# Values in pairs, full-width turns of the maxima, v on 128 rows, and the maxima's rows sent from ScalarE's queue

### Which function is being tuned?

```python
def reference(x, scharr, W_dq, W_uq, W_dkv, W_uk, W_uv, W_o, weight):   # x: (16, 3, 256, 256)
    gray = einsum('bchw,c->bhw', x, (0.2989, 0.587, 0.114))
    edges = conv3x3(gray, scharr, padding='SAME')             # two filters
    h = abs(edges).sum(axis=1) / 2                            # (16, 256, 256)

    n = layernorm(h)                                          # over the last axis
    c_q, c_kv = n @ W_dq, n @ W_dkv                           # 256 -> 64
    Q, K, V = c_q @ W_uq, c_kv @ W_uk, c_kv @ W_uv            # 64 -> 16 heads of 16
    scores = einsum('bqhd,bkhd->bhqk', Q, K) / sqrt(16)
    attn = softmax(where(causal, scores, -inf))
    h = h + einsum('bhqk,bkhd->bqhd', attn, V).reshape(16, 256, 256) @ W_o

    return h + layernorm(h) @ sign(weight).T
```

### Which lines change?

The maxima's parts stand in a 128-column tile (`top_parts`, zero beyond the 24 columns in use), so their turn is a 128 x 128 transpose and not a 128 x 24 one. The matrix for v gets 64 zero rows, and v is computed from all 128 rows of `c_t`. The values of two groups of heads are computed one after the other into the two halves of bank 6, and one VectorE transpose of 128 x 512 turns both; there are two such pairs per image and not four single groups. The filters of image `i+3` move from the fourth segment to the third, right behind a pair of values, and their absolute values on ScalarE move with them. The DMA of the maxima's rows is issued by ScalarE right after its copy, and no longer by SyncE.

```diff
@@ -135,7 +135,7 @@
...
 top_rest = sb("top_rest", [P, T, HALF])
-top_parts = sb("top_parts", [P, T, PARTS, HALF], BF16)
+top_parts = sb("top_parts", [P, T, P], BF16)
 top_rows = sb("top_rows", [PARTS * HALF, S], BF16)
@@ -162,7 +162,7 @@
...
 ps_mt = bank[:, 5, :].bitcast(BF16)
-ps_o = bank[:, 6, 0:S]
+ps_o = bank[:, 6, :].rearrange("p (x s) -> p x s", x=2)
 ps_yt = bank[:, 6, :].rearrange("p (c s) -> p c s", c=T)
@@ -312,11 +312,6 @@
...
-    def load_max_rows(n, hf):
-        need(sp, mt_copied, 2 * n + hf + 1)
-        sp.dma_start(q_st[KQ:KM, n % 2, hf * HALF:(hf + 1) * HALF, :],
-                     top_rows[:, :]).then_inc(row_in[hf], 16)
-
     def store_z(n):
@@ -362,15 +357,11 @@
...
             load_outputs()
-        if live(i - 1):
-            load_max_rows(i - 1, 1)
         if live(i + 1):
...
             store_z(i - 3)
-        if live(i):
-            load_max_rows(i, 0)
         if live(i + 4):
@@ -400,7 +391,7 @@
...
     def draw_masks():
-        pool.wait_ge(cleared, 6)
+        pool.wait_ge(cleared, 8)
         for m in (ident, ident_bf):
@@ -442,18 +433,19 @@
...
     def cut_max(n, hf):
         k = 2 * n + hf + 1
+        cuts = top_parts[:, :, 0:PARTS * HALF].rearrange("p t (c h) -> p t c h", c=PARTS)
         half = top[:, :, hf, :, :].rearrange("p t i x -> p t (i x)")
...
         need(pool, mt_done, k - 1)
-        pool.tensor_copy(top_parts[:, :, 0, :], half).then_inc(cut[0], 1)
+        pool.tensor_copy(cuts[:, :, 0, :], half).then_inc(cut[0], 1)
         pool.wait_ge(cut[0], k)
-        pool.tensor_tensor(top_rest[:, :, :], half, top_parts[:, :, 0, :],
+        pool.tensor_tensor(top_rest[:, :, :], half, cuts[:, :, 0, :],
                            ALU.subtract).then_inc(cut[1], 1)
         pool.wait_ge(cut[1], k)
-        pool.tensor_copy(top_parts[:, :, 1, :], top_rest[:, :, :]).then_inc(cut[2], 1)
+        pool.tensor_copy(cuts[:, :, 1, :], top_rest[:, :, :]).then_inc(cut[2], 1)
         pool.wait_ge(cut[2], k)
-        pool.tensor_tensor(top_parts[:, :, 2, :], top_rest[:, :, :], top_parts[:, :, 1, :],
+        pool.tensor_tensor(cuts[:, :, 2, :], top_rest[:, :, :], cuts[:, :, 1, :],
                            ALU.subtract).then_inc(cut[3], 1)
...
     def normalize(n, c):
@@ -477,6 +469,8 @@
...
     pool.memset(mask_kq[:, :, :], 0.0).then_inc(cleared, 1)
+    pool.memset(w_v[0:DC, :], 0.0).then_inc(cleared, 1)
+    pool.memset(top_parts[:, :, :], 0.0).then_inc(cleared, 1)
     draw_masks()
@@ -548,7 +542,7 @@
     def copy_v(n):
...
         act.wait_ge(ones_set, 1)
-        need(act, o_done, NG * upto(n - V_RING))
+        need(act, o_done, T * upto(n - V_RING))
         nc.scalar.copy(v_ring[:, n % V_RING, :, :, 0:DK],
@@ -558,10 +552,15 @@
...
+    def send_max_rows(n, hf):
+        act.wait_ge(mt_copied, 2 * n + hf + 1)
+        nc.scalar.dma_start(q_st[KQ:KM, n % 2, hf * HALF:(hf + 1) * HALF, :],
+                            top_rows[:, :]).then_inc(row_in[hf], 16)
+
     def exp_first(n, g):
...
         act.wait_ge(k0_done, at + 1)
-        need(act, o_done, at - NG + 1)
+        need(act, o_done, T * (n - 1) + g // 2 + 1)
         nc.scalar.activation(probs[:, g, :, 0:S], ps_k0, ACT.Exp, scale=SCALE).then_inc(exp0_done, 1)
...
     def exp_second(n, g):
@@ -585,6 +584,7 @@
...
             copy_max_rows(i - 1, 1)
+            send_max_rows(i - 1, 1)
         if live(i - 3):
@@ -601,16 +601,17 @@
...
             exp_second(i - 1, 2)
+        if live(i + 3):
+            both_edges(i + 3)
         if live(i):
             copy_max_rows(i, 0)
+            send_max_rows(i, 0)
         if live(i + 2):
...
             exp_second(i - 1, 3)
-        if live(i + 3):
-            both_edges(i + 3)
         if live(i + 2):
@@ -697,14 +698,14 @@
...
-    def turn_values(n, g):
-        c, x = g // 2, g % 2
-        dve.wait_ge(o_done, NG * n + g + 1)
+    def turn_values(n, c):
+        dve.wait_ge(o_done, T * n + c + 1)
         need(dve, attn_done, T * (n - 1) + c + 1)
-        nc.vector.transpose(u[:, c, x, :, :].rearrange("p q d -> p (q d)"), ps_o).then_inc(o_turned, 1)
+        nc.vector.transpose(u[:, c, :, :, :].rearrange("p x q d -> p (x q d)"),
+                            ps_o.rearrange("p x s -> p (x s)")).then_inc(o_turned, 1)
...
     def invert(n, c):
-        dve.wait_ge(o_turned, NG * n + 2 * c + 2)
+        dve.wait_ge(o_turned, T * n + c + 1)
         nc.vector.reciprocal(recip[:, c, :, :], u[:, c, :, :, DK]).then_inc(recip_done, 1)
...
     def turn_attn(n, c):
@@ -743,7 +744,7 @@
...
         if live(i - 2):
-            turn_values(i - 2, 3)
+            turn_values(i - 2, 1)
             invert(i - 2, 1)
@@ -756,8 +757,6 @@
...
             max_hi(i, 1)
-        if live(i - 1):
-            turn_values(i - 1, 0)
         if live(i):
@@ -774,7 +773,7 @@
...
         if live(i - 1):
-            turn_values(i - 1, 1)
+            turn_values(i - 1, 0)
             invert(i - 1, 0)
@@ -784,7 +783,6 @@
...
         if live(i - 1):
-            turn_values(i - 1, 2)
             turn_attn(i - 1, 0)
@@ -810,7 +808,7 @@
...
     def filters(n):
         pe.wait_ge(rows_in[n % 2], ROW_LOADS * 16 * (n // 2 + 1))
-        need(pe, max_hi_done, NG * upto(n - 3))
+        need(pe, max_hi_done, NG * upto(n - 4) + (3 if live(n - 3) else 0))
         need(pe, abs_done, T * n)
@@ -822,20 +820,20 @@
...
     def turn_x(n):
         pe.wait_ge(xn_done, T * (n + 1))
-        need(pe, o_turned, NG * upto(n - 4) + (1 if live(n - 3) else 0))
+        need(pe, o_turned, T * upto(n - 4))
+        need(pe, yt_copied, upto(n - 5))
         need(pe, rest_done, 2 * n)
...
     def compress(n):
         pe.wait_ge(xt_copied, n + 1)
-        need(pe, o_turned, NG * upto(n - 4) + (2 if live(n - 3) else 0))
+        need(pe, o_turned, T * upto(n - 4) + (1 if live(n - 3) else 0))
         for c in range(T):
...
     def expand_qk(n):
         pe.wait_ge(c_copied, n + 1)
-        need(pe, o_turned, NG * upto(n - 4) + (3 if live(n - 3) else 0))
         need(pe, v_copied, upto(n - 1))
@@ -849,7 +847,7 @@
...
         for t in range(T):
-            last = nc.tensor.matmul(ps_v[:, t, :], c_t[DC:2 * DC, t * P:(t + 1) * P], w_v[DC:2 * DC, :],
+            last = nc.tensor.matmul(ps_v[:, t, :], c_t[:, t * P:(t + 1) * P], w_v[:, :],
                                     start=True, stop=True)
@@ -861,6 +859,8 @@
...
             need(pe, abs_done, T * upto(n + 2))
+        if g == 3:
+            need(pe, abs_done, T * upto(n + 3))
         for b in range(2):
@@ -913,28 +913,25 @@
...
-    def values(n, g):
-        at = NG * n + g
-        if g == 0:
+    def values(n, c):
+        if c == 0:
             pe.wait_ge(v_copied, n + 1)
-        pe.wait_ge(exp1_done, at + 1)
-        need(pe, o_turned, at)
-        if g == 0:
+            need(pe, xt_copied, upto(n + 3))
             need(pe, yt_copied, upto(n - 2))
-        if g == 1:
-            need(pe, xt_copied, upto(n + 3))
-        if g == 2:
-            need(pe, c_copied, upto(n + 3))
-        if g == 3:
+        else:
             need(pe, rest_done, 2 * upto(n + 3))
-        for i in range(G):
-            nc.tensor.matmul(ps_o[i * VW:(i + 1) * VW, :], v_ring[:, n % V_RING, 0, head_of(g, i), :],
-                             probs[:, g, i, 0:S], start=True, stop=False, skip_group_check=True)
-        for i in range(G):
-            last = nc.tensor.matmul(ps_o[i * VW:(i + 1) * VW, P:S],
-                                    v_ring[:, n % V_RING, 1, head_of(g, i), :],
-                                    probs[:, g, i, S:S + P], start=False, stop=True,
-                                    skip_group_check=True)
+        need(pe, o_turned, T * n + c)
+        for x in range(2):
+            g = 2 * c + x
+            pe.wait_ge(exp1_done, NG * n + g + 1)
+            for i in range(G):
+                nc.tensor.matmul(ps_o[i * VW:(i + 1) * VW, x, :], v_ring[:, n % V_RING, 0, head_of(g, i), :],
+                                 probs[:, g, i, 0:S], start=True, stop=False, skip_group_check=True)
+            for i in range(G):
+                last = nc.tensor.matmul(ps_o[i * VW:(i + 1) * VW, x, P:S],
+                                        v_ring[:, n % V_RING, 1, head_of(g, i), :],
+                                        probs[:, g, i, S:S + P], start=False, stop=True,
+                                        skip_group_check=True)
         last.then_inc(o_done, 1)
...
     def turn_max(n, hf):
@@ -945,9 +942,7 @@
...
         for t in range(T):
-            last = nc.tensor.transpose(ps_mt[0:PARTS * HALF, t * P:(t + 1) * P],
-                                       top_parts[:, t, :, :].rearrange("p c h -> p (c h)"),
-                                       ident_bf[:, :])
+            last = nc.tensor.transpose(ps_mt[:, t * P:(t + 1) * P], top_parts[:, t, :], ident_bf[:, :])
         last.then_inc(mt_done, 1)
...
     def project(n):
@@ -958,7 +953,7 @@
...
     def turn_y(n):
         pe.wait_ge(y_done, n + 1)
```

(14 more changed lines are left out.)

### What does the profiler show before the change?

One profiled execution on the slowest core, in us unless ns is written; L12 is line 12 of the kernel. 1 busy time (PEld: TensorE's weight loads), 2 busy tenths in 40 slices (PEclk: granted clock), 3 DMA queues, 4 the chain that ended last, 5 costly groups with the idle time before them and its releaser, 6 DMA issues.

```text
span 447.3 us, 9812 instructions
## 1 busy us (share of the span) xinstructions
PE 378.0 (85%) x3652; PEld 263.5 (59%) x3652; DVE 266.8 (60%) x511; ACT 216.1 (48%) x353; POOL 159.7 (36%) x313
## 2 busy tenths in 40 slices
PE   0046667669997999999999999999999999999984
PEld 0023344446665676676666767676776767676653
DVE  1514453536766585757586776767676666676543
ACT  1024422526564565647364747473747464543530
POOL 8422241301525253535352525252434243321210
PEclk9999768969999999999999999999999999999999
DMA  4997495969486867769697868696656524452001
GB/s 121 230 206 169 129 222 159 230 157 225 117 226 160 236 154 222 186 173 234 174 208 185 195 199 203 187 216 188 153 173 166 165 74 135 138 162 69 4 23 48
DMA packets 72183, 74.03 MB, mean 165 GB/s; under 512 B 6378, under 2 KB 65994, under 8 KB 72138
## 3 DMA queue, kind: packets, MB, share of 16 engines
q1 hardware_dynamic: 72138, 73.42, 63.9%
HBM read 51.97 MB, written 21.04 MB: 163 GB/s over the span
## 4 chain that ended last, share of the span: by engine, by line
PE 64%; DMA 17%; SPq 8%; POOL 3%; issue 3%; DVE 2%; ACT 2%; DVEq 0%; ACTq 0%; POOLq 0%
PE bank L807 10%; DMA q_st<-top_rows 7%; PE bank L931 6%; PE bank L818 6%; PE bank L894 6%; DMA qk_parts<-parts 5%; PE bank L867 5%; SPq L310 5%; PE bank L833 3%; PE bank L843 3%; PE bank L852 3%; PE bank L911 3%; PE bank L896 3%; PE bank L913 3%; PE bank L869 3%
## 5 line engine op out<-in xcount | busy, mean ns | idle before, releaser
L692 DVE TENSOR_REDUCE top<-bank 128x4 f32<-128x1024 f32 x64 | 78.2, 1222 | 70.9 <-PE bank L869 70.8
L565 ACT ACTIVATE probs<-bank 128x1024 f32<-128x1024 f32 x64 | 65.5, 1024 | 33.3 <-PE bank L896 32.6
L894 PE MATMUL bank<-q_st,k_st 99*128 99x256 bf16 x256 | 46.5, 275 | 13.0 <-DMA q_st<-top_rows 12.8
L818 PE MATMUL bank<-rows,band 102*32 102x256 f32 x512 | 34.1, 411 | 25.3 <-DMA rows<-gray_padded 22.7
L867 PE MATMUL bank<-k_st,q_st 96*128 96x256 bf16 x256 | 47.2, 278 | 7.1 <-DMA k_st<-qk_parts 7.1
L685 DVE TENSOR_TENSOR rest<-bank,parts 128x512 f32<-128x512 f32 x32 | 20.6, 686 | 46.6 <-ACT parts L542 46.6
L463 POOL TENSOR_TENSOR attn<-u,recip 128x256 f32<-128x256 f32 x32 | 19.9, 620 | 70.2 <-DVE recip L708 70.2
L931 PE MATMUL bank<-probs,v_ring 128*32 128x256 f32 x512 | 41.3, 395 | 0.6 <-ACT probs L570 0.6
L697 DVE TENSOR_REDUCE top<-bank 128x4 f32<-128x512 f32 x64 | 41.2, 643 | 0.0
L519 ACT ACTIVATE edge<-bank 128x512 f32<-128x512 f32 x32 | 19.1, 597 | 45.1 <-PE bank L818 45.1
L818 PEld LDWEIGHTS bank<-rows,band 102*32 102x32 f32 x512 | 18.5, 117 | 37.7 <-issue 32.6
(11 more groups left out here) (89 smaller groups left out, 719.8 us busy)
## 6 DMA issues: line engine op xcount, KB each, us to landing
x_sb<-in_x SPq DMA_DIRECT2D x16, 768.0 KB, 7.3
rows<-gray_padded SPq DMA_DIRECT2D x48, 256.0 KB
qk_parts<-parts SPq DMA_DIRECT2D x16, 768.0 KB, 4.5
q_st<-qk_parts SPq DMA_DIRECT2D x96, 128.0 KB, 2.9
k_st<-qk_parts SPq DMA_DIRECT2D x96, 128.0 KB, 2.9
gray_padded<-gray SPq DMA_DIRECT2D x16, 258.0 KB, 3.4
out_dram<-z SPq DMA_DIRECT2D x16, 256.0 KB, 2.6
rows<-gray_padded SPq DMA_DIRECT2D x32, 24.0 KB
```

The lines of the kernel that those rows point to most:

```text
L565: nc.scalar.activation(probs[:, g, :, 0:S], ps_k0, ACT.Exp, scale=SCALE).then_inc(exp0_done, 1)
L692: nc.vector.tensor_reduce(top[:, 1, g // 2, :, g % 2], ps_hi, AX.X, ALU.max, negate=True).then_inc(max_hi_done, 1)
L818: last = nc.tensor.matmul(ps_edge[b * RB:(b + 1) * RB, t, f, :], band[0:KC, f, :], rows[0:KC, n % 2, t * (P // RB) + b, :], start=True, st ...
L894: nc.tensor.matmul(ps_k0[:, i, :], k[:, hh, 0:P], q[:, hh, :], start=(i == b * two), stop=False, skip_group_check=True)
```

### How fast was the old version?

| | before |
|---|---|
| time, median of 3 runs | 449.64 us (448.22 to 449.69) |
| the profiled execution's own time | 449.56 us |
| its span in the profile | 447.3 us |
| TensorE matmul (PE) busy | 378.0 us (85%), 3652 instructions |
| VectorE (DVE) busy | 266.8 us (60%) |
| ScalarE (ACT) busy | 216.1 us (48%) |
| GpSimd (POOL) busy | 159.7 us (36%) |
| mean granted TensorE clock | 0.973 of full speed |

### Faster or slower?

Change in run time: +1.7%.

| | before | after |
|---|---|---|
| time, median | 449.66 us (448.22 to 450.91, 4 runs) | 457.33 us (454.27 to 459.36, 4 runs) |
| the profiled execution's own time | 449.56 us | 454.27 us |
| its span in the profile | 447.3 us | 452.4 us |
| PE busy | 378.0 us | 369.3 us |
| mean granted TensorE clock | 0.973 | 0.953 |

The kernel became slower: the ratio of after to before is 1.0166, with a 95% interval of 1.0089 to 1.0243. The time of 457.33 us lies above the range of 424 to 447.

The account below looks back on a forecast made before the run. TensorE was taken to set the pace at 23.48 us an image. Savings of 1.45 us an image over 14.3 images, 20.7 us, less about 6 us for new waits, gave 434 us, range 424 to 447.

Parts of the forecast that it names:

- The step that failed: At the wait for the maxima's rows, 0.62 us an image: a queue of their own should hide most of it.
- The term for TensorE's own work: On TensorE: seven fewer changes of tile shape save 0.7 us an image, and the filters' hold of 0.13 us goes.
- The term for new waits: First half's later turn, the shared bank held by the pair's turn, ScalarE's issuing: 0.4 us an image, about 6 us lost.
- The prediction's rival: Transfer still 5.87 us, first half's rows 2 us late, 0.62 wait stays: 1.17 us an image, 466 us; slower given 0.11.

### Why was the prediction wrong?

The maxima of an image's scores travel in two halves of eight heads each: turned on TensorE, copied by ScalarE, sent by DMA as rows that the second scores read. The main cause: TensorE now comes sooner to the scores that need the second half's maxima, and the transfer that brings these maxima comes no sooner. From the turn of the second half to the scores that read it, TensorE had 6.07 us of work before the change and has 4.93 after it, because one value group and some changes of tile shape left this stretch. From the same turn to the landing of the rows it was 5.91 us before and 6.05 after (means of nine images). A transfer that had just been hidden came out by over a microsecond. Over these nine images the hold there grew from 3.2 to 12.7 us, of which some 3 us are a wait for ScalarE: 2.9 and 3.5 us of hold stay there in two kernels in which no image waits for these rows.

One image shows it. Before:

```profile
203.38 0.28 PE L948 MATMUL bank<-ident_bf,top_parts 128*24 128x128 bf16 x2
...
205.65 4.53 DMA q_st<-top_rows
```

The rows land at 210.18, 6.80 us after the turn began at 203.38. After the change the turn of the same image begins at 205.35 and its rows land at 212.15, again 6.80 us later. TensorE waited 0.62 us for them before and waits 1.75 us after.

With these rows issued ahead of the pixel rows, and all of TensorE's part of the change kept, the transfer took 2.29 us, no image waited for it, and the kernel took 443.65 us, a ratio to before of 0.9895 (0.9863 to 0.9926). The same kernel with the rows issued behind the pixel rows took 458.99 us, a ratio of 1.0263 (1.0184 to 1.0341). That pair differs in nothing else.

- The step that failed: the prediction said that a queue of its own should hide most of the wait for the rows. The second half's transfer takes about as long from ScalarE's queue as from SyncE's, from issue to landing: 5.04 us against 4.80 in the kernel before, 4.98 against 5.51 in the kernel after. The kernel before with nothing but the queue moved took 448.75 us, a ratio of 0.9998 (0.9954 to 1.0041). The pixel rows are under way when the maxima are sent, whoever sends them; with the large transfers held back until the maxima had landed, it was 2.86 us. The wait was also sized from one image, 0.62 us; over nine images before it was 0.36 us an image (3.2 us in nine), so hiding all of it could have given some 5 us, not 9. The Trainium skill states the rule, in "DMA: Bandwidth & Descriptors", section "Issuing engines are not separate DMA queues": transfers issued by different engines run on the same 16 DMA engines and interleave. The traces agree: 5.04 and 4.80 us behind the same pixel rows.
- The term for TensorE's own work had the right mechanism and was too small. Seven changes of tile shape at 0.10 us and a hold of 0.13 at the filters were forecast, 0.83 us an image; 1.29 were saved (22.64 to 21.35). The values gave 0.59, the two turns of the maxima 0.20, the two products that follow values or stand ahead of a turn 0.20, and v, the scores that stood ahead of values and smaller groups the rest. One change was counted for each narrow group, but such a group costs at both of its ends: eight matmuls behind values took 1.83 us (207.18 to 209.01), and behind scores 1.73 (208.12 to 209.85, after). The 0.59 of the values holds the 0.13 at the filters, and that hold did not go: behind its new place it is 0.23 us an image (2.1 in nine). In "TensorEngine Tiling (Array Packing)", section "Key Properties", the Trainium skill says that a change of tiling mode drains TensorE. The trace agrees as far as it goes: it shows 0.10 us at such a border (eight matmuls in 1.93 us before a narrow transpose and 1.83 before a full one), not the drain itself.
- The term for new waits was far too small. The prediction set 0.4 us an image against the gain. Held time grew by 1.9 us an image (from 3.4 to 20.3 us in nine). It feared for the first half, whose turn now stands behind the filters; there the work between turn and use fell from 7.41 to 4.41 us, and the rows landed after 4.39 us on average, which cost 3.8 us in nine images. Here the queue did matter: the first half's transfer took 3.69 us from ScalarE's queue, and 2.29 us sent from SyncE's, where it stands ahead of the gray store and the load of the next image. At the second half, where it expected a gain, the hold grew by 9.5 us.
- The prediction's rival, that the transfer takes as long on the new queue, was the mechanism that came true. It was placed at the first half alone and priced at 2 us an image, so it ended at 466 us.
- The prediction took TensorE to stay the engine that sets the pace. Work taken from it then turned into waiting: its busy time fell by 8.7 us and the kernel became slower. Even with the rows not read at all, the kernel took 434.99 us with images 22.40 us apart, not 21.35: the filters then wait for VectorE's reduction (6.2 us in nine images), which in the image that was read stands behind ScalarE's gray, and the third group's scores for an exponential of ScalarE (2.9 us).
- Part of the loss came through TensorE's clock. In the wait of 3.97 us that ended at 116.41, and after the one of 1.88 us that ended at 259.37, the granted clock is 0.5, which is 1.2 GHz, for 6.8 and 3.4 us; before the change there is no such stretch between 99 and 447 us. The second one lies in the nine images and cost 1.7 us there.
- How much of the loss the pairs alone bring, and how much the full turns and v on 128 rows, was not tried apart. Nor was the kernel before tried with its rows issued ahead of the pixel rows, so how much of the gain at 443.65 us is TensorE's saved work stays open.

The granted clock, kernel after, in three windows around the first of these waits (us, PE busy, PEld, DVE, ACT, POOL, PEclk, DMA share, GB/s):

```profile
106.00:113.00 7.00, 4.75 (x48) 3.18 (x40) 4.56 (x11) 3.52 (x7) 3.72 (x6) 1.00 1.09 210
113.00:120.00 7.00, 3.59 (x20) 2.57 (x21) 1.38 (x2) 2.62 (x5) 1.94 (x5) 0.51 0.61 162
120.00:127.00 7.00, 7.00 (x90) 4.90 (x87) 4.09 (x7) 1.61 (x4) 0.62 (x1) 1.00 0.59 158
```

TensorE is busy for 4.75 of 7 us in the first window and for 3.59 in the second, and the clock falls to 0.51 in that one; in the third, with TensorE busy throughout, it is 1.00.

### What carries over to other kernels?

Before work is taken from the busiest engine, measure for each transfer it waits on how long the transfer takes from its source to its landing, and how much of that engine's work lies between the same two points: here 5.91 us against 6.07, so of a saving of 1.14 us in that stretch all but 0.16 could only become a wait. Here a small urgent transfer was made early by what was issued ahead of it, not by the queue it was issued from: the same 12 KB took 2.29 us ahead of the pixel rows and 5.51 us behind them, on one queue. And a large transfer that is held back for a small one needs its own slack checked, since holding the pixel rows until the maxima had landed moved the wait to the filters, and the kernel was no faster than before the change (450.73 us).

### What did the runs show of the hardware?

The small transfer is delayed mostly ahead of its first packet. In the kernel after, the second half's transfer of the image above, issued at 206.42 by ScalarE on its own queue, has its first packet at 210.69 and its last one ends at 211.42, while a packet of it takes 0.03 us (median). Over the nine images the first packet comes 3.19 us after the issue on average (1.39 to 4.62), the packets spread over 1.12 us, and the landing follows 0.67 us later. In the last four images, with no pixel rows under way, the first packet comes after 1.38 us, the packets take 0.26 us, and the whole transfer takes 2.2 us. The Trainium skill states in "DMA: Bandwidth & Descriptors", section "Queues, rings and completion order", that each DMA engine goes round between the queues packet by packet. No run here shows that, because the trace does not tell on which engine a packet ran; what holds the first packet for 4.3 us on a queue that carries nothing else was not taken apart here.
